# A transformer block in fp32 pieces: a new order for the attention unit's work, and a quarter of the probability moves issued by ScalarE

## What was changed

The work of a unit is dealt anew over its slot on all five engines. Q0 of a unit is now projected in the unit's own slot, right after its first two score tiles; all eight output products of unit U-1 stand in slot U, two between the last score tiles and the others at the end; the V projections of an even slot stand among the score tiles. ScalarE rounds group 0 of the moved probabilities (`p_round(U - 1, 0)`) in the next slot, behind the first two exponentials and Q0. The multiply of the output weights by the gate goes from GpSimd to VectorE (`scale_wo`). The loads of weights, and of the rows at the change of the sequence, are moved to match. Of each group's 16 moves SyncE issues 12 and ScalarE the last four (`move_last`), between its own instructions.

```diff
+        PLACE = [{name: k for k, name in enumerate(names.split())} for names in (
+            "q0 z1 v0 z0 o4 o5 v1 v2 v3 o6 Q1 K1 K0 o7 o0 o1 o2 o3",
+            "q0 z1 z0 o4 o5 o6 Q1 K1 K0 o7 o0 o1 o2 o3")]
...
+        def move_block(engine, g, row, col):
+            engine.dma_start(pT_lo[g][Q4 * col:Q4 * (col + 1), row].bitcast(F32).rearrange("p j t i -> p (j t i)"),
+                             turned[g][Q4 * row:Q4 * (row + 1), col].rearrange("p j t i -> p (j t i)")) \
+                  .then_inc(p_moved[g], 16)
...
@@ SyncE
-            def move_probs(U, g):
+            def move_probs(U, g, before_last=lambda: None):
                 sp.wait_ge(turn_done, QT * U + (QT if g == 0 else TPG))
-                for row in range(4):
+                for row in range(3):
                     for col in range(4):
-                        sp.dma_start(pT_lo[g][Q4 * col:Q4 * (col + 1), row].bitcast(F32).rearrange("p j t i -> p (j t i)"),
-                                     turned[g][Q4 * row:Q4 * (row + 1), col].rearrange("p j t i -> p (j t i)")) \
-                          .then_inc(p_moved[g], 16)
+                        if (row, col) == (2, 3):
+                            before_last()
+                        move_block(sp, g, row, col)
...
@@ GpSimd
-                split_qk(U + 1, first_of(U - 1, 1 - par) + PROJ[Q0] + 1)
-                split_wo(U - 1, b if b_wo is None else b_wo, first_of(U, par) + OUT_LOW + 4)
+                at = first_of(U, par)
+                split_probs(U - 1, 0)
+                split_qk(U + 1, at + PLACE[par]["q0"] + 1)
                 if pair is not None:
-                    split_wv(pair)
+                    split_wv(pair, at + PLACE[0]["v3"] + 1)
                 split_probs(U, 1)
-                split_probs(U, 0)
+                split_wo(U, at + PLACE[par]["o3"] + 1)
...
@@ ScalarE
+            def move_last(U, g):
+                act.wait_ge(turn_done, QT * U + (QT if g == 0 else TPG))
+                for col in range(4):
+                    move_block(act, g, 3, col)
...
                 softmax_exp(U, par, 7)
                 softmax_exp(U, par, 6)
+                proj("q0", Q0)
+                p_round(U - 1, 0)
                 softmax_exp(U, par, 5)
+                z(1)
                 softmax_exp(U, par, 4)
-                z_round(at + PV_HIGH, 1, bank_of(par, PV_HIGH))
+                v(0)
+                z(0)
                 softmax_exp(U, par, 3)
+                move_last(U, 1)
+                v(1)
                 softmax_exp(U, par, 2)
-                z_round(at + PV_LOW, 0, bank_of(par, PV_LOW))
                 softmax_exp(U, par, 1)
+                v(2)
+                v(3)
                 softmax_exp(U, par, 0)
...
-                proj(K0)
-                proj(K1)
-                proj(Q1)
+                proj("Q1", Q1)
+                proj("K1", K1)
+                move_last(U, 0)
+                proj("K0", K0)
                 p_round(U, 1)
-                proj(Q0)
-                p_round(U, 0)
-                if par == 0:
-                    for k in range(4):
-                        v_round(at + V_PAIR + k, k, bank_of(par, V_PAIR + k))
...
@@ VectorE
+            def scale_wo(u, b):
+                dve.wait_ge(wo_loaded, 16 * (u + 1))
+                dve.wait_ge(ga_loaded, 16 * (b + 1))
+                v.tensor_tensor(wo_raw[:, :], wo_raw[:, :], ga_row[:, :], ALU.mult).then_inc(wo_scaled, 1)
...
                 M(7)
                 M(6)
                 T(7)
-                for t in range(TPG):
-                    low(t)
-                low_ready()
+                proj("q0", Q0)
                 T(6)
                 M(5)
                 M(4)
+                z(1)
+                values(0)
                 T(5)
-                z_rest(U - 1, 1 - par, halves, 1, bank_of(par, PV_HIGH))
+                T(4)
+                z(0)
                 M(3)
                 M(2)
...
@@ TensorE
-                pe.wait_ge(bank_emptied, before[0] + 1)
+                pe.wait_ge(bank_emptied, before + 1)
                 scores(U, 7)
                 scores(U, 6)
+                proj("q0", U, Q0)
+                scores(U, 5)
+                z(1)
+                v(0)
+                scores(U, 4)
+                pe.wait_ge(bank_emptied, use("q0") + 1)
+                scores(U, 3)
+                z(0)
+                scores(U, 2)
+                scores(U, 1)
+                out(4)
+                out(5)
+                scores(U, 0)
+                for k in range(1, 4):
+                    v(k)
+                out(6)
+                if has_next:
+                    proj("Q1", U + 1, Q1)
+                    proj("K1", U + 1, K1)
+                    proj("K0", U + 1, K0)
+                out(7)
                 for t in range(TPG):
-                    low(t)
-                scores(U, 5)
-                scores(U, 4)
...
+                    out(t)
```

More of the change, by code:

```diff
@@ L200, in block_kernel, with bank_of @@
         FIRST_V = 12
-        SECOND_K0, SECOND_K1, SECOND_Q1, SECOND_Q0 = range(16, 20)
-        OUT_LOW, PV_HIGH, PV_LOW, PROJ, V_PAIR = 0, 4, 5, [7, 9, 11, 13], 14
-        OUT_HIGH = [6, 8, 10, 12]
+        SECOND_Q1, SECOND_K1, SECOND_K0 = range(16, 19)
+        PLACE = [{name: k for k, name in enumerate(names.split())} for names in (
+            "q0 z1 v0 z0 o4 o5 v1 v2 v3 o6 Q1 K1 K0 o7 o0 o1 o2 o3",
+            "q0 z1 z0 o4 o5 o6 Q1 K1 K0 o7 o0 o1 o2 o3")]
+        ROUND = [{name: k for k, name in enumerate([n for n in place if n[0] != "o"])} for place in PLACE]
         K0, K1, Q1, Q0 = range(4)
         def first_of(U, par):
-            return 16 * U - 2 * (1 - par)
-        def bank_of(par, place):
-            return ps_x[(place - 2 * (1 - par)) % 4][:, :]
+            return 16 * U + 2 * par + 1
+        def bank_of(par, name):
+            return ps_x[(2 * par + 1 + PLACE[par][name]) % 4][:, :]
         def rounded_before(U, par):
-            return 8 * U + (4 if par else 2)
+            return 8 * U + (3 if par else 1)
         SLOT_31 = first_of(ATT - 1, 1)
-        SLOT_32 = SLOT_31 + 14
+        OUT_31 = ["q0", "z1", "z0"] + [f"o{t}" for t in (4, 5, 6, 7, 0, 1, 2, 3)]
+        SLOT_32 = SLOT_31 + len(OUT_31)
         BANKS_ALL = SLOT_32 + 10
@@ L258, in block_kernel @@
         acc_loaded = sem("acc_loaded")
+        x_b1_loaded = [sem(f"x_b1_loaded{g}") for g in range(NG)]
         ln_stat = sem("ln_stat")
@@ L350, in load_head, with load_qk @@
                   .then_inc(loaded, 16)
-            def load_qk(u, head):
-                sp.wait_ge(wqk_split, u)
+            def load_qk(u, head, waited=False):
+                if not waited:
+                    sp.wait_ge(wqk_split, u)
                 load_head(wqk_raw[:, :, :, :].rearrange("p k c n -> p (k c n)"), head, 0, wqk_loaded, 2)
@@ L366, in load_wv, with slot @@
                   .then_inc(wv_loaded, 16)
-            def move_probs(U, g):
+            def move_probs(U, g, before_last=lambda: None):
                 sp.wait_ge(turn_done, QT * U + (QT if g == 0 else TPG))
-                for row in range(4):
+                for row in range(3):
                     for col in range(4):
-                        sp.dma_start(pT_lo[g][Q4 * col:Q4 * (col + 1), row].bitcast(F32).rearrange("p j t i -> p (j t i)"),
-                                     turned[g][Q4 * row:Q4 * (row + 1), col].rearrange("p j t i -> p (j t i)")) \
-                          .then_inc(p_moved[g], 16)
-            def slot(U, head=None, wo_head=None, pair=None):
-                if head is not None:
-                    load_qk(U + 2, head)
+                        if (row, col) == (2, 3):
+                            before_last()
+                        move_block(sp, g, row, col)
+            def slot(U, head=None, wo_head=None, pair=None, between=lambda: None):
                 if wo_head is not None:
                     load_wo(U, wo_head)
-                move_probs(U, 1)
-                move_probs(U, 0)
                 if pair is not None:
                     load_wv(*pair)
+                between()
+                move_probs(U, 1)
+                if head is None:
+                    move_probs(U, 0)
+                else:
+                    move_probs(U, 0, before_last=lambda: sp.wait_ge(wqk_split, U + 2))
+                    load_qk(U + 2, head, waited=True)
             sp.dma_start(cT[:, :, :], c_T).then_inc(cT_loaded, 16)
@@ L418, in _ @@
             load_head(wo_raw[:, :], 0, 3, wo_loaded)
+            load_wv(1, 2)
             sp.wait_ge(h1_stored, 32)
-            slot(0, pair=(1, 2))
+            slot(0)
             slot(1, 3, 1)
@@ L424, in _, with load_h1 @@
                 slot(FIRST_LOOP + 2 * it + 1, 2 * it + 5, 2 * it + 3)
-            slot(H - 2, 0, H - 2, (H // 2, 0))
-            sp.wait_ge(bank_filled, first_of(H - 2, 0) + V_PAIR + 4)
-            for g in range(NG):
+            def load_h1(g):
```

(243 more changed lines are left out.)

40 lines of the change are left out of this document (21 added, 19 removed).

## The computation

```python
h = _layernorm(x, axis=-1) * (1 + ca) + sa
k = jnp.einsum('ihd,bpd->biph', W_K, h)
q = jnp.einsum('ihd,bpd->biph', W_Q, h)
v = jnp.einsum('ihd,bpd->biph', W_V, h)
scores = jnp.einsum('biph,biqh->biqp', k, q)
masked = scores * mask - jnp.float32(10000000000.0) * (1.0 - mask)     # mask: lower triangle
attn = jax.nn.softmax(masked / jnp.sqrt(jnp.float32(d_head)), axis=-1)
z = jnp.einsum('biqp,biph->biqh', attn, v)
out = jnp.einsum('df,bqf->bqd', W_O, z_flat)
x = x + ga * out
...
x = x + gb * _L0_ffn_ref(h2, ...)
```

## The kernel as it stood

| what | value |
|---|---|
| time, median of 3 runs (lowest, highest) | 1887.48 us (1886.49, 1888.64) |
| the profiled execution: time, span | 1884.81 us, 1883.0 us |
| TensorE (PE) busy | 1729.8 us, 92% |
| VectorE (DVE) busy | 1052.4 us, 56% |
| GpSimd (POOL) busy | 805.2 us, 43% |
| ScalarE (ACT) busy | 666.7 us, 35% |
| DMA queue 1, share of 16 engines | 35.0% |
| SyncE's issues of the moves (SPq L374) on the chain that ended last | 21% of the span |

### Profiler output for the unedited kernel

One profiled execution on the slowest core, in us unless ns is written; L12 is line 12 of the kernel. 1 busy time (PEld: TensorE's weight loads), 2 busy tenths in 40 slices (PEclk: granted clock), 3 DMA queues, 4 the chain that ended last, 5 costly groups with the idle time before them and its releaser, 6 DMA issues.

```text
span 1883.0 us, 25840 instructions
## 1 busy us (share of the span) xinstructions
PE 1729.8 (92%) x8544; PEld 1457.7 (77%) x8544; DVE 1052.4 (56%) x1780; ACT 666.7 (35%) x1329; POOL 805.2 (43%) x581
## 2 busy tenths in 40 slices
PE   6988898988989889898998989889799999999998
PEld 3677797877978778687887878778666788888886
DVE  5755666557665576565656655576755333333335
ACT  5443343433434333434343434434552111111111
POOL 2156554465544655445565445654732202211200
PEclk8999999999999999898999989999998999999999
DMA  7644335443454456444433444335510000000002
GB/s 257 209 103 103 95 100 125 109 106 87 108 123 110 108 174 184 113 119 109 107 95 100 109 117 107 102 84 146 146 45 34 6 29 34 33 0 33 0 0 89
DMA packets 80626, 181.71 MB, mean 96 GB/s; under 512 B 18855, under 2 KB 18855, under 8 KB 79550
## 3 DMA queue, kind: packets, MB, share of 16 engines
q1 hardware_dynamic: 80574, 181.04, 35.0%
HBM read 69.81 MB, written 10.50 MB: 43 GB/s over the span
## 4 chain that ended last, share of the span: by engine, by line
PE 51%; SPq 21%; DVE 13%; issue 6%; ACT 5%; DMA 3%; DVEq 0%; ACTq 0%
SPq L374 21%; PE ps_x L1328 10%; PE ps_x L1329 10%; PE ps_x L1330 10%; PE ps_s L1328 5%; PE ps_s L1397 5%; PE ps_s L1330 5%; PE ps_s L1329 5%; DVE nmax L967 3%; DVE acc L991 2%; DMA pT_lo<-turned 2%; DVE turned L977 2%; DVE ps_s L965 1%; ACT pT_hi L708 1%; ACT probs L702 1%
## 5 line engine op out<-in xcount | busy, mean ns | idle before, releaser
L560 POOL TENSOR_TENSOR pT_lo<-pT_lo,pT_hi 128x512 fp32r<-128x512 f32 (+2 forms) x320 | 365.9, 1178 | 584.1 <-ACT pT_hi L708 584.0
L702 ACT ACTIVATE probs<-ps_s,nmax 128x1024 f32<-128x1024 f32 (+7 forms) x256 | 189.4, 740 | 325.5 <-DVE nmax L967 320.3
L708 ACT ACTIVATE pT_hi<-pT_lo 128x512 fp32r<-128x512 f32 (+2 forms) x320 | 159.9, 575 | 222.4 <-DMA pT_lo<-turned 222.4
L977 DVE STREAM_TRANSPOSE turned<-probs 128x1024 f32<-128x1024 f32 (+7 forms) x256 | 193.7, 767 | 76.4 <-ACT probs L702 76.0
L1397 PE MATMUL ps_s<-k_hi,q_hi 128*128 128x384 f32 (+5 forms) x384 | 125.5, 384 | 108.6 <-ACT probs L702 104.8
L1328 PE MATMUL ps_x<-hT_hi,wqk_hi 128*128 128x512 f32 x512 | 200.1, 391 | 2.4 <-DVE hT_lo L914 2.4
L1329 PE MATMUL ps_x<-hT_lo,wqk_hi 128*128 128x512 f32 x512 | 199.5, 390 | 0.0
L1330 PE MATMUL ps_x<-hT_hi,wqk_lo 128*128 128x512 f32 x512 | 199.4, 389 | 0.0
L967 DVE TENSOR_REDUCE nmax<-ps_s 128x1 f32<-128x1024 f32 (+7 forms) x256 | 194.1, 758 | 8.7
L991 DVE SCALAR_TENSOR_TENSOR acc<-ps_x,rinv,acc 128x512 f32<-128x512 f32 x256 | 177.4, 726 | 0.0
L1397 PEld LDWEIGHTS ps_s<-k_hi,q_hi 128*128 128x128 f32 x384 | 77.5, 211 | 125.7 <-ACT probs L702 108.9
(11 more groups left out here) (171 smaller groups left out, 4098.5 us busy)
## 6 DMA issues: line engine op xcount, KB each, us to landing
pT_lo<-turned SPq DMA_DIRECT2D x512, 128.0 KB, 2.3
pT_lo<-turned SPq DMA_DIRECT2D x512, 64.0 KB, 2.0
wqk_raw<-w_attn SPq DMA_DIRECT2D x32, 512.0 KB, 3.5
wf_land<-w_routed SPq DMA_DIRECT2D x6, 1538.0 KB
wv_raw<-w_attn SPq DMA_DIRECT2D x16, 512.0 KB, 3.6
wo_raw<-w_attn SPq DMA_DIRECT2D x32, 256.0 KB, 3.0
wmod_a<-w_mod SPq DMA_DIRECT2D x4, 1024.0 KB, 10.9
acc<-x_in SPq DMA_DIRECT2D x4, 1024.0 KB, 6.9
```

The lines of the kernel that those rows point to most:

```text
L560: nc.gpsimd.tensor_tensor(p_part(pT_lo, g, part), p_part(pT_lo, g, part).bitcast(F32), p_part(pT_hi, g, part).bitcast(F32), ALU.subtract). ...
L702: nc_act.activation(probs_tile(i).rearrange("p (a n) -> p a n", n=n), score_tile(i), ACT.Exp, bias=nmax[:, i:i + 1], accum_out=rsum[:, par ...
L708: nc_act.activation(p_part(pT_hi, g, part), p_part(pT_lo, g, part).bitcast(F32), ACT.Copy) \
L977: v.transpose(turned[g][:, :, 0:i + 1, i % TPG, :].rearrange("p c j i -> p j c i"), probs_tile(i).rearrange("p (j c k) -> p j c k", c=4, k ...
```

## On the chip

The kernel now needs 6.8% less time.

The changed kernel takes 1760.03 us (median of 4 runs, 1756.09 to 1761.04) where the kernel before took 1888.06 us beside it: a ratio of 0.9317, 95% interval 0.93 to 0.9335. It is faster by 128 us.

The account below looks back on a forecast made before the run. TensorE was taken to bound the attention slots save for one hole per even slot; 1887.5 - 104.8 (waiting) - 22 (clock) = about 1760 us, with 8 us left for new waits: predicted 1768 us, range 1744 to 1805.

Parts of the forecast that it names:

- What bounds the kernel: Attention slots: TensorE bounds the kernel, save for one hole at the start of each even slot; odd slots end densely.
- The wait that goes: Start of even slots: TensorE's waiting for the first exponential to free a score bank, 104.8 us, goes.
- new waits: Allowance of 8 us for short new waits, also at the change of the sequence.
- The clock: Behind each even slot's hole: 4.9 us at 0.70, some 1.5 us lost, 22 us over 15 slots, regained.
- Which edit does it: Group 0's rounding, behind two exponentials and Q0, should find twelve SyncE moves (about 7.6 us) and four ScalarE moves landed.
- The way to a slower kernel: Every slot: ScalarE's four issues and group 1's rounding delay the first exponential some 5 us, 31 units, about 1915 us.

## Looking back

### Why the prediction came out right, and which terms were off

The main cause: at the start of every even slot TensorE no longer stands still for the first exponential. That exponential stood in ScalarE's program behind a rounding that waited for DMA moves. The wait of the scores for exponentials fell from 104.8 us to 7.6 us, and the clock, which was low behind these holes, stayed up; the busy time of the same 8544 matmuls fell by 33.4 us, most of it by the clock. With the early rounding and all moves on SyncE put back, and everything else of the change kept, the kernel took 1875.59 us, so nearly all of the gain hangs on this hole. With the rounding late again and nothing else moved, all moves still on SyncE, it took 1752.41 us: the place of this one step is worth 123 us there.

- **What bounds the kernel: right.** The forecast said that TensorE was dense but for one hole in each even slot, and that odd slots ended without one. In the kernel before, fifteen such holes hold 99.2 of the 104.8 us. In the trace after, TensorE is busy for the whole of each stretch from 200 to 600 us and from 700 to 1100 us.
- **The wait that goes: 104.8 us forecast, 97.2 us measured** (104.8 - 7.6). The forecast left 8 us for new waits, which makes 96.8 us less idle time; it fell by 92.1 us. Against the 97.2 us, 5.1 us stand elsewhere, in the main VectorE's sums at 10.6 us where they were 5.6 us.
- **The clock: the term that was mis-sized, 22 us forecast, 33.4 us of busy time measured.** The forecast took the stretch of 4.9 us behind one hole, at a mean clock of 0.70, some 1.5 us lost, for all fifteen. That hole, the one that ends at 1025.10 us, was the mildest: the 8 us behind it ran at 0.82, those behind the other fourteen at 0.61 to 0.80. Three of these windows, in the kernel before:

```profile
226.57:234.57 8.00, 8.00 (x26) 7.14 (x27) 7.86 (x11) 2.69 (x6) 7.77 (x7) 0.61 0.13 40
...
1025.10:1033.10 8.00, 8.00 (x37) 7.39 (x37) 7.85 (x11) 2.70 (x6) 7.70 (x6) 0.82 0.20 66
1104.14:1112.14 8.00, 8.00 (x27) 7.12 (x28) 7.85 (x11) 2.69 (x6) 7.70 (x6) 0.64 0.19 66
```

  The share of full clock that was missing in these windows, times 8 us, adds up to 34.7 us over the fifteen, 2.3 us for each; this is an estimate from the fifteen windows. That the clock and not the new order of the matmuls shortens the busy time, the two kernels with all moves on SyncE show: they differ in the place of the rounding alone, and TensorE is busy 1724.8 us with it early and 1691.6 us with it late. In the slow stretches matmuls run at the lower of two levels, 1.2 GHz instead of 2.4 GHz: right behind a hole before, one pair of matmuls of 384 columns started 0.64 us after the last (1025.91 to 1026.55 us); at the same place after, 0.36 us (987.57 to 987.93 us). The Trainium skill, "TensorE: Matmul & The Clock Gate", Part 1, names 1.2 GHz and 2.4 GHz as the two states of the clock gate; the two spacings here fit that.
- **The two errors ran opposite ways, and that is luck.** Idle time fell by 4.7 us less than forecast (92.1 against 96.8 us) and busy time by 11.4 us more (33.4 against 22 us). In sum the span fell by 125.5 us where the forecast had 119 us, and the time came to 1760.03 us against 1768 us.
- **Which edit does it: only half seen.** The forecast counted on twelve moves on SyncE and four on ScalarE for the late rounding to find its data. It does find it, but the split was not needed: with all sixteen on SyncE and the rounding late the kernel took 1752.41 us. The moves on ScalarE matter only where the rounding stands ahead of the exponential: there they took 1875.59 us to 1787.98 us in the new order, and 1886.82 us to 1832.14 us in the old one. They are two remedies for one hole, and their gains do not add. The saving is of issue time: with the moves split in the old order SyncE issues 24 moves in 15.8 us where 32 took 20.2 us. The Trainium skill, "DMA: Bandwidth & Descriptors", section "Issuing engines are not separate DMA queues", says that issuing on several engines saves only the sequencer's time; the trace agrees, as a move of 128 KB lands no sooner after its issue than before, 3.6 us against 2.3 us.
- **What the forecast passed over: GpSimd.** The forecast gave the gain to the place of ScalarE's rounding alone. In the old order, with that edit and no other, the kernel took 1893.07 us: GpSimd, which works in the order of its program, came to the output weights later, and TensorE waited 63.1 us for them. With the output weights put first on GpSimd as well it took 1830.83 us. The change moves that work too, `split_wo` to the slot's end and the multiply to VectorE, and in its trace TensorE does not wait for output weights at all. Whether the new order needs both of these moves was not tried.
- **The way to a slower kernel did not come.** Four move issues on ScalarE ahead of K0's rounding, and the rounding of group 1 behind it, were to hold up the first exponential of every slot, for about 1915 us. Late in an odd slot of the changed kernel the issues ran from 976.00 to 978.45 us, while TensorE was still at K0; K0's rounding began at 978.71 us, as soon as its bank was filled, the rounding of group 1 ended at 982.65 us, and the first exponential still waited 1.12 us for its row maximum.

### What to carry to other kernels

When an engine that works in program order has a step that waits for a transfer, look at what stands behind that step; moving it behind the next work on the bottleneck's path may be worth more than a faster transfer. Then follow the moved step to the engine that consumes it: in the old order here the wait went to GpSimd's queue and ate the whole gain until that order was changed too. And price a hole with the slow clock behind it, over several holes and not one: here a third as much again as the waiting.

### What the runs showed of the hardware

- Behind holes of 2 us the clock was low in some slots and full in others. In the new order, with nothing taken back but the rounding of group 0 to the slot's end, TensorE stood still for 2.03 us, and the next 4.9 us ran at a mean of 0.65. At the next even slot, behind another hole of 2.03 us, the same stretch ran at 1.00. The first hole, the stretch behind it, and the stretch behind the second (columns: us, busy us of TensorE, its weight loads, VectorE, ScalarE, GpSimd, then clock, DMA share, GB/s):

```profile
935.90:938.00 2.10, 0.07 (x2) 0.03 (x1) 0.00 (x0) 2.09 (x4) 2.09 (x4) 1.00 0.01 4
938.00:942.90 4.90, 4.90 (x16) 4.12 (x17) 4.10 (x5) 1.94 (x4) 4.83 (x6) 0.65 0.36 115
1012.05:1016.95 4.90, 4.90 (x23) 4.27 (x24) 4.11 (x5) 1.94 (x4) 4.82 (x7) 1.00 0.24 71
```

  A hole of 2.06 us in the old order, with the rounding late, was followed by 4.9 us at 1.00 too:

```profile
1005.90:1010.80 4.90, 4.90 (x22) 4.06 (x23) 2.57 (x7) 1.58 (x5) 0.00 (x0) 1.00 0.65 186
```

- ScalarE issues a move at about SyncE's price: four in 2.45 to 2.48 us, some 0.62 us each, against 20.18 / 32 = 0.63 us on SyncE before and 15.82 / 24 = 0.66 us with the moves split in the old order.
- A table load of 1.28 us on ScalarE stands ahead of the first exponential in six of the fifteen even slots, those in the loop of the second sequence, in the kernel before as in the new one; in the loop of the first sequence there is none. Where the rounding stands ahead of the exponential, the load adds its time to the hole. In the kernel before the holes are 5.8 to 6.5 us long in the first loop and 7.2 to 7.4 us, but for one of 9.3 us, in the second. Without the load the exponential starts 1.45 us after the rounding, as in the rows here; with it, at the hole that ends at 1025.10 us, 2.86 us after (1020.98 to 1023.84 us).

```profile
539.06 1.55 ACT L708 ACTIVATE pT_hi<-pT_lo 128x512 fp32r<-128x512 f32 x4 [5.83 <-DMA pT_lo<-turned]
540.51 1.09 ACT L702 ACTIVATE probs<-ps_s,nmax 128x1024 f32<-128x1024 f32 x1
```

```profile
541.75 1.01 PE L1397 MATMUL ps_s<-k_hi,q_hi 128*128 128x384 f32 x2 [5.78 <-ACT probs L702]
```

  Where the rounding is late, the load fits into the wait for the row maximum: in the changed kernel it runs from 982.66 to 983.94 us, with the exponential at 985.06 us.
